# Decoder block on one core: output gating moved from GpSimd to VectorE, roots issued earlier, the keys' square sums four at a time, and another order around the first two query tiles

## The chip, the cores and the metric

One core of a Trainium2 chip runs the whole program. The core has TensorE (PE; its weight loads are shown as PEld), VectorE (DVE), ScalarE (ACT), GpSimd (POOL) and SyncE (SP, which here only issues DMAs). The metric is the device time of one execution in microseconds. The kernel before takes 427.34 us, the median of 2 runs (427.18 and 427.5).

## The reference, cut to what matters

A decoder layer on x of 16 sequences x 64 tokens x 256 features: a chunked linear attention that learns at test time (16 heads of 16), a cross attention (16 heads of 128), and a feed-forward layer with 8-bit rounding. Each is added to its input and normalised. All that the change touches is in the first two:

```
# first attention, four chunks of 16 tokens, one after the other
kh = ki @ S;  kh_hat = (kh - mean) * rsqrt(var + 1e-6)
g = w * kh_hat + b - (vi - ki);  v_new = centred(g * w) * rstd
qh = qi @ S - tril(qi ki^T) * eta @ v_new
o = qi + (w * normed(qh) + b);   S = S - (ki * eta)^T @ v_new
# gate and norm of its output
og = o * sigmoid(x @ Wg1 @ Wg2);  og = og * rsqrt(mean(og*og) + 1e-6)
x1 = layernorm(x + (og * norm_w) @ Wo)
# cross attention
q = rmsnorm(x1 @ XWq) * gq;  k = rmsnorm(ctx @ XWk) * gk
x2 = layernorm(x1 + softmax(q k^T / sqrt(128)) (ctx @ XWv) @ XWo)
```

## The kernel before, in words

The program is written engine by engine, each with its own list, and semaphores tie the lists together. The order within an engine is the order in which the Python text calls the functions; no scheduler touches it. It has three stages.

**Preparation**, to about 56 us: loads, projections, quantised weights.

**Four chunks**, 56 to 183 us. Everything of the first attention lies as two halves `h` of 16 groups each. In each chunk `c` TensorE runs six bursts of 64 small matmuls on 32x32 tiles: `state_products(c, 0)` and `(c, 1)` (L562, keys and queries times the state), `scores_ttt(c + 1, 0)` and `(c + 1, 1)` (L554), `own_terms(c, 0)` and `(c, 1)` (L572, the output and the state's increase). Chunk 0 has no state products, chunk 3 no scores. VectorE works for half 0 and then for half 1: `state_read` (L1194 to L1197, variance of kh), `chain` (L1217 to L1237, from the root of the variance to the four pieces of `ub`, which `own_terms` multiplies), and then for both halves `after_own_terms` (L1247 to L1255, reads the output and adds to the state, on which the next chunk's state products wait). Square roots are ScalarE's (`root_of`, L919). A normalised output then takes four passes on GpSimd (`out_gated`, L1497 to L1501), a square on ScalarE (`gated_square`, L931), a sum, a root and a reciprocal, a scaling on GpSimd (`out_scaled`, L1505) and a transpose on VectorE (`out_c`, L1273). For the last chunk VectorE does all of it, after the last `own_terms`.

Between the bursts lie 32 **key units** of the cross attention (`keys`, counts in `KEY_PLACES`): a 128x512 product (L535) on TensorE in bank 6 or 7, on ScalarE a square (L909) and a scaled copy (L913) of it, and on TensorE a sum of the squares over partitions (`key_sum`, L525) by a one-hot 128x32 operand, which puts each head's row into its own place of bank 5. After every second unit two sums are made, for an even and an odd head. Units 0 to 15 are the first half of the sequences, units 16 to 31 the second. ScalarE takes the root of each half (L900), SP turns the rows through DRAM (L359, L362), VectorE inverts (L1279), SP writes them out (L366) and reads them back, spread over partitions, as `rkb` (L374), by which the scores are multiplied.

**Pipeline over eight tiles** of 128 tokens, from 183 us: in step `i` TensorE does the queries of tile `i` (`q_quarter` 0 to 3, L628), the sum of their squares (L644), scores (L671), for tile `i - 1` the transposed probabilities (`p_transpose`, L662), the context (L686) and its output (L694), for tile `i - 2` and `i - 3` the feed-forward layer, and for tile `i + 2` the first attention's output projection (`ttt_out`, L737). VectorE and GpSimd normalise it (L1369, L1333, L1334, GpSimd's L1523 and L1524, L1339), TensorE transposes it (L745) and ScalarE copies it to `x1t` (L1015). ScalarE's `exp_p` (L1029) is the softmax's exponential; for tile 0 VectorE, for later ones GpSimd scales before and after it.

## Time and profile before

| | us |
|---|---|
| median of 2 runs | 427.34 |
| profiled execution | 431.24 |
| its span, first to last instruction | 429.4 |
| TensorE busy | 363.6 |
| VectorE busy | 263.6 |
| ScalarE busy | 190.8 |
| GpSimd busy | 123.3 |

The profiled execution's own time is 431.24 us, its span 429.4 us. Times in rows count from the span's start. "Idle before" of an instruction names the instruction that ended the wait; "issue" means that the engine waited for nothing that the profile shows. A row of matmuls in 32-bit floats counts two records for each matmul of the program, and as many weight loads.

### The profile page before, as it was taken

The page shows a single profiled execution, that of the slowest core. Times are in us where ns is not written, and L with a number is a line of the kernel's source. Part 1 is how long each engine was busy: PE and PEld are TensorE (multiplying, and loading weights), DVE is VectorE, ACT ScalarE, POOL GpSimd, SP SyncE. Part 2 cuts the span into 40 slices and gives each one's busy share as a digit, 9 for nine tenths or more (in the row PEclk, how much of TensorE's full clock was granted, in tenths as well). Part 3 has the DMA queues.
Part 4 walks back from the last instruction along what each step waited for, and adds up shares of the span by engine and source line. Part 5 has one row for each costly group of instructions (what it writes and reads, how often), then busy time and mean ns, then how long its engine had stood idle before and what let it go on. Part 6 is the DMA issues. An engine that isn't in the chain of part 4 may idle for free.

```text
span 429.4 us, 11505 instructions
## 1 busy us (share of the span) xinstructions
PE 363.6 (85%) x5050; PEld 247.9 (58%) x5050; DVE 263.6 (61%) x494; ACT 190.8 (44%) x352; POOL 123.3 (29%) x132
## 2 busy tenths in 40 slices
PE   3999979779968828279799999999999999988942
PEld 3444845334434303169669788796877969673711
DVE  1579936479998694731615385674847657493464
ACT  3035954454625214304452655555565655653120
POOL 3032792004041040110206152351534416052001
PEclk9999979997979685759899999999999999996775
DMA  8991000000043000390101010010202000000000
GB/s 256 243 372 26 1 3 5 5 3 3 8 152 101 7 0 2 86 172 2 49 2 50 2 50 2 22 42 12 51 2 61 3 14 0 14 2 12 2 0 24
DMA packets 17632, 19.98 MB, mean 47 GB/s; under 512 B 3360, under 2 KB 15024, under 8 KB 17328
## 3 DMA queue, kind: packets, MB, share of 16 engines
q1 hardware_dynamic: 17552, 19.24, 16.6%
q8 instruction: 40, 0.66, 0.6%
q14 instruction: 8, 0.07, 0.0%
q10 hardware_dynamic: 32, 0.02, 0.0%
...
## 4 chain that ended last, share of the span: by engine, by line
PE 73%; DVE 9%; ACT 6%; issue 5%; POOL 4%; DMA 1%; SPq 1%; POOLq 0%; DVEq 0%; ACTq 0%
PE ps L628 14%; PE ps L694 12%; PE ps L535 8%; PE ps L686 5%; PE ps L446 5%; PE ps L525 4%; PE ps L671 4%; PE ps L572 3%; PE ps L713 3%; PE ps L554 3%; PE ps L644 2%; PE ps L737 2%; PE ps L562 2%; PE ps L731 1%; PE ps L662 1%
## 5 line engine op out<-in xcount | busy, mean ns | idle before, releaser
L628 PEld LDWEIGHTS ps<-x1t,xwq 128*128 128x128 f32 x512 | 63.1, 202 | 10.2 <-issue 5.3
L628 PE MATMUL ps<-x1t,xwq 128*128 128x128 f32 x512 | 66.0, 288 | 3.4 <-ACT qsq L988 2.5
L694 PE MATMUL ps<-mvo,cxp 128*128 128x256 f32 x256 | 60.0, 390 | 0.1
L694 PEld LDWEIGHTS ps<-mvo,cxp 128*128 128x128 f32 x256 | 48.9, 195 | 7.1 <-issue 0.7
L535 PE MATMUL ps<-ctxt,xwk 128*128 128x512 f32 x64 | 40.4, 739 | 2.4 <-issue 2.2
L909 ACT ACTIVATE ksq<-ps 128x512 f32<-128x512 f32 x32 | 19.0, 593 | 42.6 <-PE ps L525 31.2
L981 ACT ACTIVATE qt<-ps 128x512 f32<-128x512 f32 x32 | 19.1, 596 | 40.2 <-PE ps L628 40.2
L1523 POOL TENSOR_SCALAR rstd<-mv 128x1 f32<-128x1 f32 x24 | 5.2, 218 | 109.2 <-DVE mv L1334 109.2
L525 PE MATMUL ps<-ksq,onehot 128*32 128x512 f32 x64 | 22.9, 720 | 8.6 <-ACT ksq L909 8.6
L686 PE MATMUL ps<-pt,ctx 64*128 64x512 f32 x64 | 24.8, 702 | 0.0
L1536 POOL TENSOR_TENSOR rq<-rq,mhalf 128x16 f32<-128x16 f32 x8 | 23.3, 2908 | 0.7
L1024 ACT ACTIVATE cxp<-ps 128x512 f32<-128x512 f32 x32 | 18.1, 607 | 11.6 <-PE ps L686 11.5
L913 ACT ACTIVATE kt<-ps,gks 128x512 f32<-128x512 f32 x32 | 21.8, 682 | 0.0
L1381 DVE TENSOR_TENSOR gs<-ps,s 128x352 f32<-128x352 f32 x16 | 8.4, 525 | 21.1 <-PE ps L713 21.1
L988 ACT ACTIVATE qsq<-ps 128x512 f32<-128x512 f32 x32 | 19.0, 594 | 3.8 <-PE ps L644 3.8
L671 PEld LDWEIGHTS ps<-kt,qt 128*64 128x64 f32 x512 | 16.2, 138 | 7.6 <-ACT qt L981 5.3
L1339 DVE TENSOR_SCALAR x<-rr,mv,rstd 128x256 f32<-128x256 f32 x16 | 6.6, 413 | 22.5 <-POOL rstd L1524 22.5
L554 PE MATMUL ps<-kq,kb 32*32 32x16 f32 x1024 | 11.9, 185 | 9.9 <-issue 8.9
L554 PEld LDWEIGHTS ps<-kq,kb 32*32 32x32 f32 x1024 | 10.7, 112 | 16.0 <-issue 15.0
L1497 POOL TENSOR_TENSOR oR<-qhR,ors 128x512 f32<-128x512 f32 x3 | 3.2, 1057 | 57.5 <-DVE ors L1264 57.5
L535 PEld LDWEIGHTS ps<-ctxt,xwk 128*128 128x128 f32 x64 | 11.7, 216 | 12.4 <-issue 7.9
L1542 POOL TENSOR_TENSOR pr<-pr,rsm 128x1024 f32<-128x1024 f32 x7 | 13.3, 1902 | 19.0 <-DVE rsm L1409 19.0
...
## 6 DMA issues: line engine op xcount, KB each, us to landing
rkb<-kscale SPq DMA_DIRECT2D x16, 256.0 KB, 4.1
...
```

What stands on the lines that cost most here:

```text
L446: last = mm(bank(bk), w[:, k * D + hh * P:k * D + (hh + 1) * P], xt[:, k * B * T + half * BANK:k * B * T + (half + 1) * BANK], start=k == ...
L525: mm(bank(5)[rows, :], onehot[:, at:at + 32], ksq[:, (n % 2) * BANK:(n % 2 + 1) * BANK], start=h < 2, stop=h >= XH - 2).then_inc(sem("k_su ...
L535: mm(bank(6 + n % 2), xwk[:, h * XD:(h + 1) * XD], ctxt[:, half * BANK:(half + 1) * BANK], start=True, stop=True)\
L554: last = mm(ps[part, 4 * BANK + g * C:4 * BANK + (g + 1) * C], kb[part, g * 32:(g + 1) * 32], kq[part, col:col + C], start=True, stop=True)
L628: last = mm(bank(n % 2, P, t * P), xwq[qn][:, k * BANK + t * P:k * BANK + (t + 1) * P], x1t[:, (i % 2) * D + k * P:(i % 2) * D + (k + 1) * ...
L671: last = mm(ps[b2 * T:(b2 + 1) * T, 4 * BANK + h * T:4 * BANK + (h + 1) * T], qt[:, h * P + b2 * T:h * P + (b2 + 1) * T], kt[:, (i * XH + ...
L686: turn_done(mm(bank(bk), ctx2[rows, b * CD:(b + 1) * CD], pt[rows, :].rearrange("p (h q) -> p h q", q=P)[:, :, b2 * T:(b2 + 1) * T], start ...
L694: last = mm(bank(6 + turn_of[("y", i, 0)] % 2, D), cxp[:, h * P:(h + 1) * P], mvo[:, h * D:(h + 1) * D], start=h == 0, stop=h == XH - 1)
L909: A(ksq[:, (n % 2) * BANK:(n % 2 + 1) * BANK], bank(6 + n % 2), ACT.Square).then_inc(sem("k_squared"), 1)
L913: A(o, bank(6 + n % 2).rearrange("p (i t) -> p i t", t=P), ACT.Copy, scale=gks[:, 1:2]).then_inc(sem("key_emptied"), 1)
L981: A(qt[:, qn * BANK:(qn + 1) * BANK], bank(n % 2), ACT.Copy).then_inc(sem("q_copied"), 1)
L1536: GP.tensor_tensor(rq[:, :], rq[:, :], mhalf[:, :], ALU.pow).then_inc(sem("rq_ready"), 1)
```

## The change

- **Sums of the key squares.** Units now alternate between the halves (`unit_of`): four following units are two heads of each half, whose sums lie in the four column groups of the array. Every fourth unit four sums are made together, out of four `ksq` buffers instead of two. There is one root (of all 128 rows) after unit 31, one pass through DRAM and one reciprocal.
- **Output gating.** GpSimd now only prepares, in all four chunks, `qbR * sgR` and `sgR * w`, after VectorE's chains of chunk 0. VectorE does `out_normed` between `chain(c, 1)` and `after_own_terms(c, 0)`, `out_gated(c - 1)` before `after_own_terms(c, 1)`, and the last scaling inside `out_c` in the next chunk.
- **ScalarE's order.** A root at the start of the chunks brings its table in. `state_root(c, 0)` and the last chunk's `output_root` stand ahead of the key units, `gated_square` behind the second last group of them.
- **TensorE's order in a chunk.** `own_terms(c, 0)` stands ahead of `scores_ttt(c + 1, 1)`; in chunk 3 three key units move behind it.
- **Pipeline.** `ttt_out(i + 2)` stands ahead of `p_transpose` and `ffn_down`. Around tile 1 the square sums, query quarter 3 and the first scores come earlier; on ScalarE `exp_p(0)` stands behind the first query quarter of tile 1 instead of ahead of it. The first two norms, and tile 0's query norm, take a root on ScalarE and a reciprocal on VectorE instead of a power on GpSimd.

```diff
+        def unit_of(n):
+            return n % 2, n // 4 * 2 + n % 4 // 2
...
         # SP
-            roots_to_rows(0)
             sp.wait_ge(sem("mg_done"), 2 * 2)
             load_xwq(0)
             load_x()
-            scales_out(0)
             sp.wait_ge(sem("og_ready"), 2)
             load_xwq(1)
             load_xwq(2)
+            roots_to_rows(0)
             roots_to_rows(1)
             sp.wait_ge(sem("mg_done"), 2 * NCH)
             load_xwq(3)
             sp.wait_ge(sem("k_summed"), NKU)
+            scales_out(0)
             scale_rows(0)
...
         # TensorE
-                if n >= 2 and n % 2 == 0:
-                    key_sum(n - 2)
-                    key_sum(n - 1)
+                if n >= 4 and n % 4 == 0:
+                    for m in range(n - 4, n):
+                        key_sum(m)
...
                     scores_ttt(c + 1, 0)
                     keys(next(places))
+                own_terms(c, 0)
+                if c < NCH - 1:
+                    keys(next(places))
                     scores_ttt(c + 1, 1)
-                keys(next(places))
-                own_terms(c, 0)
                 keys(next(places))
                 own_terms(c, 1)
...
                     q_quarter(i, 2)
+                if i == 1:
+                    square_sums(i, 0)
+                    q_quarter(i, 3)
+                if nxt2:
+                    ttt_out(i + 2)
                 if prev:
                     p_transpose(i - 1)
                 if last3:
                     ffn_down(i - 3)
-                if cur:
+                if cur and i != 1:
                     square_sums(i, 0)
-                if nxt2:
-                    ttt_out(i + 2)
...
         # ScalarE
-                    if n >= 2:
-                        act.wait_ge(sem("k_summed"), n - 1)
+                    if n >= 4:
+                        act.wait_ge(sem("k_summed"), n - 3)
...
+            A(eps_t[:, 2:3], eps_t[:, 1:2], ACT.Sqrt)
             for c in range(NCH):
...
+                state_root(c, 0)
+                if c >= 2:
+                    output_root(2 * c - 2)
                 output_square(c - 1)
                 keys(places[0])
-                state_root(c, 0)
                 if c < NCH - 1:
                     k_blocks(c + 1)
                 keys(places[1])
...
+                keys(places[-2])
                 gated_square(c - 1)
-                keys(places[-2])
-                output_root(2 * c)
                 keys(places[-1])
+            output_root(2 * NCH - 2)
             key_unit(next(units))
...
+                if nxt2 and i < 0:
+                    first_roots(i + 2)
                 if cur:
                     q_quarter(i, 0)
+                    if i == 1:
+                        exp_p(0)
                     q_quarter(i, 1)
...
         # VectorE
+            def out_normed():
+                step(V.tensor_tensor(groups(oR[:, :], DH), groups(qhR[:, :], DH), spread(ors[:, :], G, DH), ALU.mult))
+
+            def out_gated(c):
+                own = slice(c * CW, (c + 1) * CW)
+                dve.wait_ge(sem("out_terms"), 2 * c + 2)
+                step(V.tensor_tensor(oR[:, :], oR[:, :], sgR[:, own], ALU.mult))
+                V.tensor_tensor(oR[:, :], oR[:, :], qbR[:, own], ALU.add).then_inc(sem("og_ready"), 1)
...
             def out_c(c):
-                dve.wait_ge(sem("og_final"), c + 1)
+                step(V.tensor_tensor(groups(oR[:, :], DH), groups(oR[:, :], DH), spread(ors[:, :], G, DH), ALU.mult))
...
                 if c >= 2:
+                    output_inverse(2 * c - 2)
                     out_c(c - 2)
...
                 chain(c, 1)
                 if c >= 1:
-                    dve.wait_ge(sem("qh_used"), c)
-                if c == 2:
-                    key_scales(0)
+                    out_normed()
                 after_own_terms(c, 0)
                 if c >= 1:
-                    output_sums(2 * c)
+                    out_gated(c - 1)
                 after_own_terms(c, 1)
                 if c >= 1:
-                    output_inverse(2 * c)
+                    output_sums(2 * c)
...
         # GpSimd
-            for c in range(NCH - 1):
-                out_gated(c)
-                out_scaled(c)
+            pool.wait_ge(sem("ub_ready"), 4 * 2)
+            for c in range(NCH):
+                own = slice(c * CW, (c + 1) * CW)
+                GP.tensor_tensor(qbR[:, own], qbR[:, own], sgR[:, own], ALU.mult).then_inc(sem("out_terms"), 1)
+                pool.wait_ge(sem("out_terms"), 2 * c + 1)
+                GP.tensor_tensor(chunk4(sgR[:, own]), chunk4(sgR[:, own]), per_feature(wR[:, :]), ALU.mult).then_inc(sem("out_terms"), 1)
```

Three places show how this moves instructions. The first is TensorE from the first scores of chunk 1 on (L554, now L561, are scores; L572, now L579, own terms; L562, now L569, state products; L535, now L542, key products; L525, now L533, their sums). Before:

```order
L554 MATMUL ps<-kq,kb 32x16 x64
L535 MATMUL ps<-ctxt,xwk 128x512
L525 MATMUL ps<-ksq,onehot 32x512 x2
L554 MATMUL ps<-kq,kb 32x16 x64
L535 MATMUL ps<-ctxt,xwk 128x512 x2
L525 MATMUL ps<-ksq,onehot 32x512 x2
L572 MATMUL ps<-ak,ub 32x48 x64
L535 MATMUL ps<-ctxt,xwk 128x512 x2
L525 MATMUL ps<-ksq,onehot 32x512 x2
L572 MATMUL ps<-ak,ub 32x48 x64
```

and now:

```order
L561 MATMUL ps<-kq,kb 32x16 x64
L542 MATMUL ps<-ctxt,xwk 128x512
L579 MATMUL ps<-ak,ub 32x48 x64
L542 MATMUL ps<-ctxt,xwk 128x512 x2
L533 MATMUL ps<-ksq_129,onehot 32x512
L533 MATMUL ps<-ksq_130,onehot 32x512
L533 MATMUL ps<-ksq_131,onehot 32x512
L533 MATMUL ps<-ksq_74,onehot 32x512
L561 MATMUL ps<-kq,kb 32x16 x64
L542 MATMUL ps<-ctxt,xwk 128x512 x2
L579 MATMUL ps<-ak,ub 32x48 x64
```

The first own terms moved ahead of the second scores, and four sums, each from its own buffer, stand where there had been three pairs, one pair in each place.

The second is VectorE at the end of chunk 1, from the last pieces of `ub` to the first state read of chunk 2. Before:

```order
L1237 TENSOR_SCALAR ub<-us__111,mask_h 128x8x16 x2
L1247 STREAM_TRANSPOSE qhR<-ps 128x256
L1254 STREAM_TRANSPOSE sup<-ps 128x512
L1255 TENSOR_TENSOR st<-st,sup 128x512
L1260 TENSOR_REDUCE ovs<-osq 128x32
L1247 STREAM_TRANSPOSE qhR<-ps 128x256
L1254 STREAM_TRANSPOSE sup<-ps 128x512
L1255 TENSOR_TENSOR st<-st,sup 128x512
L1264 RECIPROCAL ors<-osd 128x32
L1194 STREAM_TRANSPOSE khR<-ps 128x256
```

and now:

```order
L1260 TENSOR_SCALAR ub<-us__111,mask_h 128x8x16 x2
L1295 TENSOR_TENSOR oR<-qhR,ors 128x512
L1270 STREAM_TRANSPOSE qhR<-ps 128x256
L1277 STREAM_TRANSPOSE sup<-ps 128x512
L1278 TENSOR_TENSOR st<-st,sup 128x512
L1300 TENSOR_TENSOR oR<-oR,sgR 128x512
L1301 TENSOR_TENSOR oR<-oR,qbR 128x512
L1270 STREAM_TRANSPOSE qhR<-ps 128x256
L1277 STREAM_TRANSPOSE sup<-ps 128x512
L1278 TENSOR_TENSOR st<-st,sup 128x512
L1283 TENSOR_REDUCE ovs<-osq 128x32
L1217 STREAM_TRANSPOSE khR<-ps 128x256
```

Three operations of 128x512 (L1295, L1300, L1301) came in; the reciprocal L1264 moved to later.

The third is ScalarE in chunk 3, from the root of the output variance on. Before:

```order
L919 ACTIVATE osd<-ovs,eps_t 128x32
L919 ACTIVATE sdc<-vs,eps_t 128x16
L931 ACTIVATE osq<-oR 128x512
L909 ACTIVATE ksq<-ps 128x512
L913 ACTIVATE kt<-ps,gks 128x4x128
L909 ACTIVATE ksq<-ps 128x512
L913 ACTIVATE kt<-ps,gks 128x4x128
L909 ACTIVATE ksq<-ps 128x512
L913 ACTIVATE kt<-ps,gks 128x4x128
L919 ACTIVATE osd<-ovs,eps_t 128x32
```

and now, from the second of three units on that had stood behind the square of `oR`:

```order
L916 ACTIVATE ksq_129<-ps 128x512
L918 ACTIVATE kt<-ps,gks 128x4x128
L916 ACTIVATE ksq_130<-ps 128x512
L918 ACTIVATE kt<-ps,gks 128x4x128
L937 ACTIVATE osq<-oR 128x512
L916 ACTIVATE ksq_131<-ps 128x512
L918 ACTIVATE kt<-ps,gks 128x4x128
L916 ACTIVATE ksq_74<-ps 128x512
L918 ACTIVATE kt<-ps,gks 128x4x128
L925 ACTIVATE osd<-ovs,eps_t 128x32
L921 ACTIVATE krow<-ps,eps_t 128x512
```

The square of `oR` (L931, now L937), which waits for the gated output, moved behind units 27 to 29, and the last output root now follows the last unit.

## Rows read from the trace of the kernel before

**Rows 1.** The page: the chain that ended last, by engine.
```profile
PE 73%; DVE 9%; ACT 6%; issue 5%; POOL 4%; DMA 1%; SPq 1%; POOLq 0%; DVEq 0%; ACTq 0%
```

**Rows 2.** Windows: start:end, length, busy PE, PEld, DVE, ACT, POOL, granted clock, DMA share, GB/s.
```profile
81.05:111.24 30.19, 24.14 (x801) 12.21 (x802) 24.53 (x52) 13.86 (x26) 5.12 (x5) 0.89 0.01 3
...
111.24:141.87 30.63, 23.05 (x801) 11.96 (x801) 25.87 (x54) 13.02 (x25) 7.07 (x6) 0.86 0.31 93
...
141.87:173.80 31.93, 23.10 (x418) 8.59 (x420) 21.59 (x48) 10.71 (x21) 5.03 (x4) 0.71 0.01 2
...
173.80:182.90 9.10, 0.94 (x5) 0.03 (x2) 8.06 (x14) 1.34 (x4) 1.38 (x1) 0.72 0.46 109
...
254.30:375.00 120.70, 120.70 (x1135) 96.98 (x1133) 74.25 (x152) 68.59 (x125) 43.21 (x44) 1.00 0.07 20
```

**Rows 3.** Timeline (start us, us, engine, line, operation), chunk 3.
```profile
147.93 0.42 DVE L1219 TENSOR_TENSOR gwx<-xh,w2R 128x256 f32<-128x256 f32 x1
...
155.84 1.06 POOL L1497 TENSOR_TENSOR oR<-qhR,ors 128x512 f32<-128x512 f32 x1 [16.16 <-DVE ors L1264]
...
157.21 1.37 DVE L1219 TENSOR_TENSOR gwx<-xh,w2R 128x256 f32<-128x256 f32 x1
...
161.14 0.63 ACT L931 ACTIVATE osq<-oR 128x512 f32<-128x512 f32 x1 [5.56 <-POOL oR L1501]
...
162.30 1.92 PE L525 MATMUL ps<-ksq,onehot 128*32 128x512 f32 x2 [8.57 <-ACT ksq L909]
```

**Rows 4.** Timeline, start of chunk 1.
```profile
87.86 0.31 ACT L919 ACTIVATE sdc<-vs,eps_t 128x16 f32<-128x16 f32 x1
...
88.20 0.25 DVE L1217 RECIPROCAL rs<-sdc 128x16 f32<-128x16 f32 x1 [4.06 <-ACT sdc L919]
...
93.70 0.48 DVE L1237 TENSOR_SCALAR ub<-us__111,mask_h 128x128 f32<-128x128 f32 x2
```

**Rows 5.** Timeline, TensorE alone: key product and sums, and tiled sums in tile 0.
```profile
83.18 1.12 PE L535 MATMUL ps<-ctxt,xwk 128*128 128x512 f32 x2 [2.17 <-issue]
...
84.23 1.05 PE L525 MATMUL ps<-ksq,onehot 128*32 128x512 f32 x4
...
141.76 2.08 PE L535 MATMUL ps<-ctxt,xwk 128*128 128x512 f32 x2
...
197.43 0.64 PE L644 MATMUL ps<-qsq,onehot 128*32 128x128 f32 x16
...
198.97 1.95 PE L628 MATMUL ps<-x1t,xwq 128*128 128x128 f32 x16
```

**Rows 6.** The chain that ended last, in order of time: start us, us, what.
```profile
92.03 1.38 issue
...
95.82 1.32 issue
...
121.05 4.21 issue
```

**Rows 7.** Groups by line, 80 to 220 us (last columns: busy us, mean ns).
```profile
L1311 DVE TENSOR_TENSOR oR<-qhR,ors 128x512 f32<-128x512 f32 x1 | 0.7, 692 | 0.1
...
L913 ACT ACTIVATE kt<-ps,gks 128x512 f32<-128x512 f32 x25 | 17.0, 682 | 0.0
```

**Rows 8.** Timeline, the first tiles of the last stage.
```profile
188.79 0.38 ACT L1015 ACTIVATE x1t<-ps 128x256 f32<-128x256 f32 x1 [7.83 <-PE ps L745]
...
188.96 0.18 DVE L1334 BATCH_NORM_AGGREGATE mv<-st 128x2 f32<-128x6 f32 x1
...
203.76 1.23 DVE L1391 TENSOR_TENSOR pr<-ps,rkb 128x1024 f32<-128x1024 f32 x1 [2.08 <-PE ps L671]
...
209.06 1.06 ACT L1029 ACTIVATE pr<-pr 128x1024 f32<-128x1024 f32 x1 [2.87 <-DVE pr L1398]
...
211.23 3.17 PE L628 MATMUL ps<-x1t,xwq 128*128 128x128 f32 x16 [2.46 <-ACT qsq L988]
```

**Rows 9.** The page, DMA issues: count, KB each, median us from issue to landing.
```profile
rkb<-kscale SPq DMA_DIRECT2D x16, 256.0 KB, 4.1
```

133 lines of the change are left out of this document (65 added, 68 removed).

## The prediction

> **What bounds the kernel now.** I read the page first. Its chain runs 73% through TensorE, and nothing else has more than 9% [rows 1]. The windows say where that is a real bound. From 254 to 375 us TensorE is busy for 120.70 of 120.70 us at the full clock [rows 2]. Work taken from other engines is worth nothing there, and a microsecond gained earlier arrives at the end as a microsecond. The four chunks are another matter. From one state read of half 0 to the next, chunks 1 and 2 take 30.19 and 30.63 us, and chunk 3 takes 31.93 us to the end of its last own terms. TensorE is busy 24.14, 23.05 and 23.10 us of these, VectorE 24.53, 25.87 and 21.59 us, the clock between 0.71 and 0.89 [rows 2]. So in each chunk the two engines wait for one another, and the question is which waits go.
>
> The timeline of chunk 3 shows the largest. VectorE's L1219 takes 0.42 us alone and 1.37 us while GpSimd gates (L1497 to L1501) [rows 3]. Then ScalarE's square of `oR` waits 5.56 us for GpSimd, the squares of the keys stand behind it, and TensorE idles 8.57 us for a key square, with own terms queued behind its sums [rows 3]. In chunk 1 the root of half 0's variance is ready at 88.17 (87.86 + 0.31), and VectorE has idled 4.06 us for it [rows 4].
>
> **The change, part by part.** Unless said otherwise, positions are in the time of before.
>
> *VectorE's work in a chunk.* Four operations of `chain` (L1218, L1219, L1221, L1222) run in step with four passes of GpSimd, once in each chunk. Three of them lose 1.37 - 0.42 = 0.95 us each [rows 3], and the first, which starts with the shorter pass of 1.06 us [rows 3], some 0.85: 3.7 us a chunk. GpSimd now has no passes there, since its eight preparing passes start behind chunk 0's chains and at about 1.4 us each (pass and gap) end near 81, before the next chain. New on VectorE are passes of 128x512 at 0.69 us [rows 7]: three in chunk 1 (2.1 us), four in chunk 2 (2.8), and in chunk 3, up to the last own terms, two (1.4). VectorE's busy time becomes 24.5 - 3.7 + 2.1 = 22.9, 25.9 - 3.7 + 2.8 = 25.0, and 21.6 - 3.7 + 1.4 = 19.3 us. To this come the gaps between dependent instructions and the wait for the root of the output sums, together about 2 us a chunk (one undisturbed chain takes from 88.20 to 94.18, 5.98 us [rows 4]). In chunk 3 VectorE also stands still for a part of the last own terms, 0.7 us. That makes 24.9, 27.0 and 22.0 us, if nothing else stops VectorE.
>
> *What else could stop it.* The root of half 0 now stands ahead of the key units, and its table is loaded in ScalarE's idle time before the chunks. Behind the variance VectorE has 1.9 us of transposing and masking anyway, so the 4.06 us go. The square of `oR` waits for VectorE's gating and stands behind three more key units, so TensorE's 8.57 us go.
>
> *The key sums.* A pair of sums (four records) takes 1.05 us, one key product (two records) 1.12 us [rows 5]: a pair costs what one matmul of its length costs, hence the two run side by side. Four side by side are shown by the tiled sums of the last stage: 16 records of 128 columns in 0.64 us, against 1.95 us for 16 untiled ones [rows 5]. I take 1.05 us for four, so sixteen pairs become eight fours, 8 x 1.05 = 8.4 us less TensorE work (twice that at half clock). The bounds are 0.64/1.95 of four plain matmuls of 1.12 us, 1.47 us, which would save 5.0 us, and four in series, 4.5 us, which would add 8 x 4.5 - 16 x 1.05 = 19.2 us. The skill's page "TensorE: Matmul & The Clock Gate" (Part 3, What overlaps and what doesn't) says that a weight load overlaps a running matmul only in another row group; four column groups share their rows, and by that rule the series value would stand. The rows speak against it, but it is a rival below.
>
> *How much of that shows.* Little. TensorE pauses inside bursts of small matmuls with "issue" as the reason, 1.38 us at 92.03 and 4.21 us at 121.05, the latter while x and query weights are loading [rows 6]. Counting records between the pauses, they come after each 256 more instructions (one burst of 64 products is 256 records), and TensorE goes on behind two following ones at 93.41 and 97.14, 3.7 us apart [rows 6]. Six bursts a chunk then cost at least 6.3 x 3.7 = 23 us whatever lies between them. So with shorter sums TensorE waits longer for instructions, ends a chunk after 23 to 26 us at full clock, and is just ahead of VectorE. The skill's page "Runtime: NRT & Kernel Launch" (Instruction fetch mechanics) calls a crossing of such a boundary mostly hidden. Were it so, TensorE would only be further ahead, and chunk 1 would begin 1 us earlier. The rows show it not hidden.
>
> *The sum of the chunks.* Chunk 0: own terms of half 0 come earlier, but the bursts now follow one another faster than their instructions, so its end stays, 0 (bounds -1 and +1). Chunks 1 to 3: 24.9 + 27.0 + 22.0 = 73.9 us against 30.2 + 30.6 + 31.9 = 92.7, -18.8 us. For stretches at half clock, where a key product takes 2.08 instead of 1.12 us [rows 5] and TensorE becomes the later one, I add 1.5 us (0 to 6).
>
> *The end of chunk 3* gets longer. Before, 9.1 us lie between the last own terms and the last transpose [rows 2], VectorE busy for 8.06. Now two key units and four sums come behind the own terms. ScalarE takes the root for chunk 2's output only after unit 31: two products at half clock 3.9 us, ScalarE's square and copy 1.2 (copy 0.68 [rows 7]), root 0.35, so VectorE inverts at +5.9; before, that was done when the own terms ended. Then follow a square and sum (1.4), the scaling and transpose of chunk 2 (1.4), reciprocal 0.3, and the nine steps of chunk 3 as before (5.8): 14.8 us, +5.7 us (+3.8 at full clock).
>
> *The first norms.* The powers go, 0.8 us, but ScalarE's list now has the root of the second tile ahead of the copy `x1t`. That copy ran at 188.79 while the second variance came at 189.14 [rows 8]. With both 0.75 us earlier and a root of 0.2 us between, `x1t` comes 0.1 us earlier than before: -0.1. GpSimd's power for tile 0's queries was under VectorE's own passes: 0.
>
> *Steps 0 and 1.* ScalarE took `exp_p(0)` at 209.06 and only then the first query quarter of tile 1, for which TensorE idled 2.46 us, and quarter 2 then took 3.17 us, against 1.95 for the like at full clock [rows 5, 8]. Now the quarter goes first, and the exponential starts 0.3 us later behind its table load. TensorE has quarters 0, 1, 2 without a stop, waits 0.9 us for the square of quarter 1, then has quarter 3 and the output projection to do while the probabilities are finished. I get the end of the scores of tile 1 3 us earlier: -3.0 (-1 to -4). In later steps TensorE has no idle time, so the new place of `ttt_out` gives 0.
>
> *Moved DMAs.* SP's list now writes the key roots only at the end of chunk 3, reads them, and issues the fourth query weights, `rkb` and the context behind. VectorE inverts them in step 0, behind the second tile's norm, whose variance comes at 189.14 [rows 8], so at about 191; a way out of some 2 us and 4.1 us for `rkb` [rows 9] make 198, and VectorE reads it at 203.76 [rows 8]: 5 us of cover, 0. The query and x loads no longer wait for half a pass of roots and go out at about 103, where instructions of TensorE may wait for them as at 121: 0 to 4 us, 0 taken, since state products are then up to date.
>
> The sum: -18.8 + 1.5 + 5.7 - 0.1 - 3.0 = -14.7 us, from the profiled execution's 431.24 us to 416.5. The median of the runs is 3.9 us lower, so 427.34 - 14.7 = 412.6; I say **412.5 us**.
>
> **The rivals.**
>
> *TensorE becomes the bound in chunks 1 and 2.* For it: at half clock a chunk is 8 x 2.0 + 2 x 2.0 + 6 x 1.8 = 31 us, as long as now, and the clock is 0.86 to 0.89 there with more work. Against it: full clock for most of it. Then only chunk 3 gains (31.9 to 22.0), -9.9 + 5.7 - 3.1 = -7 us: 420. Chance 0.2.
>
> *The fours run in series*, the rule above. Two fours a chunk add 2 x (4.5 - 2 x 1.05) = 4.8 us, of which the instruction waits hide a half; three chunks give +7: 420. Chance 0.05.
>
> *Slower.* With less work between bursts TensorE pauses more and its clock stays at half through the chunks. TensorE then needs 31 + 31 + 27 us, and since VectorE's read of the last half and TensorE's state products no longer overlap, 3.8 us come at two chunk ends: 96.6 against 92.7, +3.9. With +5.7 for the end and -3.1 later, +6.5: 434. It decides once the clock of the chunks falls below about 0.6. Chance 0.06.
>
> *More than forecast.* The clock stays full, the end costs +3.8, the stall of step 1 gives 4: -20, 407. Chance 0.14.
>
> **How the numbers follow.** My case has 0.55. The range of 406 to 421 us takes in the first, second and fourth case, and leaves out the slower one and the tails. About 2%, 8.5 us, is what a measurement of this kernel tells from no change: below 418.8 lie my case (all but a tail) and the better one, above it the others. Faster 0.72, same 0.24, slower 0.04.
>
> **What would show it.** In the profile after: the second product of `chain` (now L1242) never over 0.5 us, at its longest and not on average; eight fours of eight records at about 1.1 us (4.5 would prove the series); no wait of a key sum for ScalarE over 2 us; state reads of half 0 at intervals of 25 and 27 us; 14 to 15 us between the last own terms and the last transpose of `oR`; a clock above 0.8 in chunks 1 and 2; TensorE idle below 2 us about the start of tile 1. I am wrong if VectorE waits for state products or own terms for over 3 us a chunk, or if `rkb` comes later than the scores of tile 0.

## The result: 6% faster, below the forecast range

The changed kernel takes 403.17 us, the median of 11 runs (400.61 to 408.73); the kernel before took 429.44 us beside it (median of 10 runs, 427.04 to 434.01). The ratio is 0.939, 95% interval [0.936, 0.943]. Two later comparisons on other occasions gave 0.942 [0.936, 0.948] and 0.944 [0.937, 0.950]. Executions that lie over 1.5% above the fastest of the same kernel are left out of all ratios, not of the medians. I had forecast 412.5 us in a range of 406 to 421. The direction was right and the size was not: I forecast a gain of 14.7 us, and between profiled executions the kernel gained 27.3 us of span (429.4 to 402.1), between medians 24 to 26. The time lies below the range, so the forecast was wrong.

The page of the changed kernel, chain of what ended last, by engine:

```profile
PE 64%; DVE 19%; ACT 7%; issue 4%; POOL 2%; DMA 1%; SPq 1%; POOLq 0%; ACTq 0%; DVEq 0%
```

VectorE's share has doubled (9% to 19%) and TensorE's has fallen (73% to 64%), against [rows 1]. The windows of the changed kernel, columns as in [rows 2]; the first three are chunks 1, 2 and 3 (from one state read of half 0 to the next, the third to the end of the last own terms), the fourth is the end of chunk 3:

```profile
82.35:109.00 26.65, 20.14 (x801) 11.10 (x801) 22.71 (x54) 12.15 (x23) 0.00 (x0) 1.00 0.10 26
109.00:134.95 25.95, 21.49 (x802) 11.63 (x802) 24.27 (x57) 12.36 (x24) 0.00 (x0) 0.93 0.18 54
134.95:155.63 20.68, 13.94 (x412) 6.85 (x411) 19.31 (x51) 8.28 (x17) 0.00 (x0) 0.83 0.11 38
155.63:168.90 13.27, 4.28 (x13) 1.03 (x12) 10.57 (x18) 4.30 (x9) 0.00 (x0) 0.77 0.19 51
```

In chunks 1 to 3 VectorE is now busy for 22.71 of 26.65, 24.27 of 25.95 and 19.31 of 20.68 us; before it was 24.53 of 30.19, 25.87 of 30.63 and 21.59 of 31.93 [rows 2]. GpSimd does nothing there (x0). So VectorE's work shrank only by 1.6 to 2.3 us a chunk; most of what went are its waits, and the chunk is now nearly as long as VectorE's list with the gaps between its instructions. Waits of 0.4 to 1.2 us are left. TensorE, which needed 23 to 24 us, needs 20.14, 21.49 and 13.94.

The table gives the lengths of the stretches in each profile, in us. "To first scores" runs from the last transpose of chunk 3 to VectorE's first read of scores; "step 1" to its second read; "steps 2 to 5" to the sixth; "tail" from the eighth to the end of the span. The last three columns are experiments told below.

| stretch | before | changed | gating alone | GpSimd passes | sums in pairs |
|---|---|---|---|---|---|
| preparation | 56.1 | 57.8 | 56.3 | 57.9 | 59.1 |
| chunk 0 | 25.0 | 24.5 | 25.0 | 23.4 | 24.9 |
| chunk 1 | 30.2 | 26.7 | 31.1 | 27.4 | 28.8 |
| chunk 2 | 30.6 | 25.9 | 27.6 | 28.1 | 25.9 |
| chunk 3 | 31.9 | 20.7 | 22.4 | 24.0 | 21.3 |
| its end | 9.1 | 13.2 | 12.3 | 14.4 | 15.9 |
| to first scores | 20.9 | 18.0 | 19.3 | 19.6 | 19.4 |
| step 1 | 21.4 | 17.8 | 21.5 | 17.8 | 17.8 |
| steps 2 to 5 | 103.1 | 100.0 | 103.1 | 100.0 | 100.0 |
| steps 6, 7 | 48.7 | 48.7 | 48.7 | 48.7 | 48.7 |
| tail | 52.4 | 48.8 | 48.6 | 52.4 | 48.9 |

Between before and changed, by stretch: +1.8 (preparation, whose instructions did not change), -0.5, -3.5, -4.7, -11.2, +4.1, -2.9, -3.6, -3.1, 0, -3.6, together -27.2 us. Three of these I had put at zero: steps 2 to 5, nearly all of the way to the first scores, and the tail.

### The profile page after: what moved, and what is told of

Its sections match the earlier page's. It is cut to its first block, busy times and chain, and to the rows that moved or that the text cites. A ratio compares the mean times of both kernels' runs of the same rounds, so it can differ in the third digit from the quotient of the medians.

```text
span 402.1 us, 11509 instructions
## 1 busy us (share of the span) xinstructions
PE 339.8 (84%) x5050; PEld 239.1 (59%) x5050; DVE 259.8 (65%) x508; ACT 190.6 (47%) x354; POOL 107.4 (27%) x117
## 4 chain that ended last, share of the span: by engine, by line
PE 64%; DVE 19%; ACT 7%; issue 4%; POOL 2%; DMA 1%; SPq 1%; POOLq 0%; ACTq 0%; DVEq 0%
PE ps L636 14%; PE ps L702 12%; PE ps L454 6%; PE ps L694 4%; PE ps L542 4%; PE ps L679 4%; PE ps L721 3%; PE ps L652 2%; PE ps L561 2%; PE ps L745 2%; PE ps L670 2%; PE ps L579 2%; PE ps L739 2%; DMA wg<-in_L_attn_Wg_dram 1%; PE ps L661 1%
## 5 line engine op out<-in xcount | busy, mean ns | idle before, releaser
L636 PEld LDWEIGHTS ps<-x1t,xwq 128*128 128x128 f32 x512 | 59.2, 192 | 7.8 <-issue 4.9
L636 PE MATMUL ps<-x1t,xwq 128*128 128x128 f32 x512 | 62.1, 278 | 1.8 <-ACT x1t L1026 1.8
L702 PE MATMUL ps<-mvo,cxp 128*128 128x256 f32 x256 | 58.2, 382 | 0.4 <-DVE gs L1414 0.4
L542 PE MATMUL ps<-ctxt,xwk 128*128 128x512 f32 x64 | 38.6, 717 | 0.0
L990 ACT ACTIVATE qt<-ps 128x512 f32<-128x512 f32 x32 | 19.1, 597 | 34.6 <-PE ps L636 34.6
L916 ACT ACTIVATE ksq<-ps 128x512 f32<-128x512 f32 x32 | 19.0, 594 | 30.6 <-PE ps L542 21.6
L579 PEld LDWEIGHTS ps<-ak,ub 32*32 32x32 f32 x1024 | 12.2, 110 | 15.7 <-issue 15.7
L1414 DVE TENSOR_TENSOR gs<-ps,s 128x352 f32<-128x352 f32 x16 | 8.4, 525 | 19.9 <-PE ps L721 19.9
L579 PE MATMUL ps<-ak,ub 32*32 32x48 f32 (+1 forms) x1024 | 13.8, 200 | 8.9 <-DVE ub L1260 5.6
L1557 POOL TENSOR_TENSOR rq<-rq,mhalf 128x16 f32<-128x16 f32 x7 | 20.4, 2908 | 0.6
L694 PE MATMUL ps<-pt,ctx 64*128 64x512 f32 x64 | 19.7, 639 | 0.7 <-ACT pt L1016 0.7
L679 PE MATMUL ps<-kt,qt 128*64 128x64 f32 x512 | 18.4, 225 | 0.0
L745 PE MATMUL ps<-wo,ogt 128*128 128x256 f32 x32 | 10.0, 448 | 9.0 <-DVE ogt L1307 9.0
L542 PEld LDWEIGHTS ps<-ctxt,xwk 128*128 128x128 f32 x64 | 11.8, 214 | 8.7 <-issue 7.8
```

Of the source, the lines that this page charges most:

```text
L542: mm(bank(6 + n % 2), xwk[:, h * XD:(h + 1) * XD], ctxt[:, half * BANK:(half + 1) * BANK], start=True, stop=True)\
L579: last = mm(ps[part, g * GW + C:g * GW + C + w], ub[part, g * 32:(g + 1) * 32], ak[part, g * (C + 32):g * (C + 32) + w], start=c == 0 and ...
L636: last = mm(bank(n % 2, P, t * P), xwq[qn][:, k * BANK + t * P:k * BANK + (t + 1) * P], x1t[:, (i % 2) * D + k * P:(i % 2) * D + (k + 1) * ...
L679: last = mm(ps[b2 * T:(b2 + 1) * T, 4 * BANK + h * T:4 * BANK + (h + 1) * T], qt[:, h * P + b2 * T:h * P + (b2 + 1) * T], kt[:, (i * XH + ...
L694: turn_done(mm(bank(bk), ctx2[rows, b * CD:(b + 1) * CD], pt[rows, :].rearrange("p (h q) -> p h q", q=P)[:, :, b2 * T:(b2 + 1) * T], start ...
L702: last = mm(bank(6 + turn_of[("y", i, 0)] % 2, D), cxp[:, h * P:(h + 1) * P], mvo[:, h * D:(h + 1) * D], start=h == 0, stop=h == XH - 1)
```

## The experiments

"Slower" and "faster" count in us of the median against the changed kernel measured in the same comparison where there is one, else by the ratio to the kernel before. The kernel before itself scattered between 424 and 439 us in the comparisons (with one execution of 929 us), so small differences are read from the traces. There steps 2 to 7 come out alike to 0.03 us wherever their order is the same. Other stretches scatter. With the changed order chunk 1 begins between 79.8 and 84.5 us and takes 25.0 to 26.7 us. Chunk 3 of the kernel before took 31.9 us in its own profile, at a granted clock of 0.70, and 28.7 us at 0.84 in the profile of the first experiment below, which leaves the chunks as they were. A gain that is read against one profile of the kernel before holds such scatter.

### The output projection's place

The edit in TensorE's list; VectorE's reads and the turns of the two banks follow it:

```diff
+                if nxt2:
+                    ttt_out(i + 2)
                 if prev:
                     p_transpose(i - 1)
                 if last3:
                     ffn_down(i - 3)
                 if cur:
                     square_sums(i, 0)
-                if nxt2:
-                    ttt_out(i + 2)
```

Put into the kernel before, alone:

> The kernel before with one thing moved: the output projection of tile i + 2 stands ahead of the transposed probabilities on TensorE, VectorE reads its result first, and it takes its turn of the two banks first. Theory A (a wait hidden in the modelled busy time of the context sums): the first pair of context sums falls from 1.78 us to about 1.15 us in each step that has a projection, 0.77 us a step, six steps: 4 to 5 us faster (ratio 0.989 to 0.991). Rival, my prediction's step: TensorE has no idle time there, so nothing changes (ratio 1.000 within 0.002).

Undone in the changed kernel:

> The changed kernel with only the output projection of tile i + 2 put back behind the square sums (bank turns and VectorE's order with it). Theory A: 4 to 5 us slower than the changed kernel, ratio to the kernel before 0.949 to 0.951, the first pair of context sums 1.78 us again. Rival: as the changed kernel, 0.939.

Alone it took 418.85 us, ratio 0.985 [0.980, 0.991]; undone, 406.37 us, ratio 0.956 [0.951, 0.961]. In the traces steps 2 to 5 take 99.97 us with the move and 103.10 without it, in both kernels alike: 3.1 us, 0.82 in step 2 and 0.77 in each of the three behind it. Step 1 of the kernel before also fell, from 21.4 to 19.1 us: 0.6 of it is the same wait, 1.7 are two groups that had run at half clock (quarter 2 took 3.17 us in [rows 8] and 2.02 here, the transposes behind it 1.58 and 1.04). In the changed kernel it is otherwise: with the projection put back step 1 takes 17.49 us, with it moved 17.81. Under the new order around tile 1 the move gives nothing in step 1 and costs 0.3 us. Theory A holds in mechanism; in the kernel before its steps come to 3.7 us, less than the 4 to 5 I wrote; the rival, which is the step of my forecast, falls. The timeline of the kernel before shows the hidden wait, one step (start us, us, engine, line, operation, idle before and releaser):

```profile
292.00 1.13 PE L737 MATMUL ps<-wo,ogt 128*128 128x256 f32 x4
293.06 1.78 PE L686 MATMUL ps<-pt,ctx 64*128 64x512 f32 x4
293.24 0.42 DVE L1369 TENSOR_TENSOR rw<-ps,xn 128x256 f32<-128x256 f32 x1 [1.28 <-PE ps L737]
...
293.71 0.29 PEld L686 LDWEIGHTS ps<-pt,ctx 64*128 64x128 f32 x2 [0.36 <-DVE rw L1369]
...
296.86 1.13 PE L686 MATMUL ps<-pt,ctx 64*128 64x512 f32 x4
```

and of the changed kernel:

```profile
267.62 1.03 PE L745 MATMUL ps<-wo,ogt 128*128 128x256 f32 x4
...
270.78 1.21 PE L694 MATMUL ps<-pt,ctx 64*128 64x512 f32 x4
```

The first pair of context sums (L686) takes 1.78 us, the second pair, with the same four records, 1.13. Two banks go round among the results of this stage. The projection had one of them, the second context sum wanted it, and its weight load at 293.71 waits for VectorE's read L1369, which ends at 293.66. Now the projection lies 3 us ahead and the pair takes 1.21 us.

### The end of chunk 3 and the clock

> The changed kernel with eight more key-sized products on TensorE, into a bank that nobody reads, in the 9 us in which it waits for the end of chunk 3. Theory B (the clock of the output projection and of tile 0's queries follows what TensorE did in the stretch before): TensorE is at full clock from about 169 us on, the first projections take under 2.2 us instead of 3.78, 1.5 to 2.5 us faster than the changed kernel (ratio to the kernel before 0.934 to 0.936), provided the products end before the last transpose. Rival (the clock falls for another reason than idle time): the same as the changed kernel or up to 1 us slower.

```diff
+            pe.wait_ge(sem("qh_read"), 2 * NCH)
+            for _ in range(8):
+                mm(bank(3), xwk[:, 0:XD], xwk[:, 0:BANK], start=True, stop=True)
             pe.wait_ge(sem("o_feat"), NCH)
```

403.53 us, ratio 0.951 [0.946, 0.956], where 0.934 to 0.936 was expected: no gain. TensorE's timeline:

```profile
157.91 7.13 PE L758 MATMUL ps<-xwk 128*128 128x512 f32 x16
166.97 1.99 PE L745 MATMUL ps<-wo,ogt 128*128 128x256 f32 x8 [1.93 <-DVE ogt L1310]
...
172.08 7.16 PE L636 MATMUL ps<-x1t,xwq 128*128 128x128 f32 x48 [1.30 <-ACT x1t L1029]
```

Half of theory B holds. Behind the eight products the first projections take 1.99 us; without them they take 3.78 us in both kernels. But behind the next waits (1.38 and 1.30 us) the clock falls to half, and the queries of tile 0 take 7.16 us instead of the 5.62 of the changed kernel's profile. In this profile the gain is handed back, and the way to the first scores takes 18.6 us, within the 18.0 to 20.9 us without the products.

### Sums in pairs

> The changed kernel with the key sums made two at a time, after every second unit; order of units, buffers and everything else as changed. The two of a pair lie in two column groups. By my prediction a pair costs TensorE what a four costs, 1.05 us at full clock, so 8.4 us more TensorE work in the chunks; VectorE is the later engine there, so little shows: 0 to 2 us in the chunks, plus the half-clock stretches, in all 0 to 3 us slower than the changed kernel. Rival (TensorE decides in the chunks after all): 6 to 9 us slower.

```diff
-                if n >= 4 and n % 4 == 0:
-                    for m in range(n - 4, n):
+                if n >= 2 and n % 2 == 0:
+                    for m in range(n - 2, n):
                         key_sum(m)
```

408.69 us, ratio 0.960 [0.953, 0.967]; in that comparison the kernel with the eight products, as fast as the changed kernel is in others, took 403.53, ratio 0.951. So 4 to 5 us, by the ratios and by the medians. The table shows where, though its profile is of the longest of four executions (412.22 us): chunk 1 is 2 to 3.5 us longer than the 25.3 to 26.7 us of the profiles with fours (VectorE waits 3.44 us for own terms in it), and the end of chunk 3 is 2.7 us longer; chunk 2 does not move. My case of 0 to 3 us is too low by 1 to 2, the rival of 6 to 9 us too high: VectorE decides in chunk 2, and TensorE's pairs show in chunk 1 and behind chunk 3. Four sums cost what two did; the changed kernel has:

```profile
98.06 1.06 PE L533 MATMUL ps<-ksq,onehot 128*32 128x512 f32 x8
```

Eight records take 1.06 us; before, four took 1.05 [rows 5].

### The root of half 0

> The changed kernel with the root of half 0's variance behind the first key unit of a chunk again. My prediction's reading: VectorE waits for that root, 4 us in chunk 1 as before, less in the others; 4 to 8 us slower than the changed kernel. Rival (VectorE's wait is made up by TensorE's pauses for instructions, which TensorE has anyway): 0 to 2 us slower.

```diff
-                state_root(c, 0)
                 if c >= 2:
                     output_root(2 * c - 2)
                 output_square(c - 1)
                 keys(places[0])
+                state_root(c, 0)
```

403.98 us against 403.33 for the changed kernel beside it; ratios 0.949 [0.943, 0.955] and 0.942 [0.936, 0.948]. Chunks 1, 2 and 3 take 25.78, 25.90 and 20.68 us, against 25.82, 25.90 and 20.68 with the early root in the profile beside it. The rival holds, though for another reason than it gave. ScalarE and VectorE, start of chunk 1, with the root late again:

```profile
83.55 0.60 ACT L916 ACTIVATE ksq<-ps 128x512 f32<-128x512 f32 x1 [2.79 <-PE ps L533]
84.04 0.68 ACT L918 ACTIVATE kt<-ps,gks 128x512 f32<-128x512 f32 x1
...
84.61 0.31 ACT L925 ACTIVATE sdc<-vs,eps_t 128x16 f32<-128x16 f32 x1
...
84.95 0.25 DVE L1240 RECIPROCAL rs<-sdc 128x16 f32<-128x16 f32 x1 [0.40 <-ACT sdc L925]
```

VectorE waits 0.40 us, not the 4.06 of [rows 4]. The same place with the gating alone moved (a kernel told below):

```profile
83.96 1.12 PE L535 MATMUL ps<-ctxt,xwk 128*128 128x512 f32 x2 [2.72 <-issue]
85.02 1.54 PE L525 MATMUL ps<-ksq,onehot 128*32 128x512 f32 x4
...
86.64 0.60 ACT L909 ACTIVATE ksq<-ps 128x512 f32<-128x512 f32 x1 [5.40 <-PE ps L525]
87.13 0.68 ACT L913 ACTIVATE kt<-ps,gks 128x512 f32<-128x512 f32 x1
87.83 1.28 ACT L919 ACT_TABLE_LOAD   x1
...
89.46 0.25 DVE L1217 RECIPROCAL rs<-sdc 128x16 f32<-128x16 f32 x1 [5.09 <-ACT sdc L919]
```

The root's place cost so much because the key unit ahead of it had a wait of its own, 5.40 us: a pause of TensorE of 2.72 us ahead of the product, and then the sums L525, which ScalarE must see done before it may square into one of two `ksq` buffers. The load of the root's table adds 1.28 us. In the changed kernel the unit's wait is 2.79 us, there is no load at this place, and the root's place is worth nothing. Which of the four buffers, the other rhythm of the bursts and the early table did most was not tried. Nor was the early root alone in the kernel before, where ScalarE idles 4.10 us ahead of the unit (before 85.38); there it may well remove the wait by itself.

### The order around tile 1

> The changed kernel with the special order around tile 1 undone on TensorE and ScalarE (the exponential of tile 0 ahead of the first query quarter of tile 1, square sums, quarter 3 and first scores in their usual places); the projection stays moved. My prediction: 3 us slower than the changed kernel (1 to 4). Since the kernel before with the projection alone moved already had this step 2.3 us shorter, the rival is 1.3 us slower, with the step from the first to the second score read at 19.1 us instead of 17.8.

```diff
-                    if i == 1:
-                        exp_p(0)
...
-                if cur and i > 0:
+                if cur:
                     exp_p(i)
```

407.95 us against 403.33, 4.6 us slower; ratio 0.958 [0.952, 0.963]. Step 1 takes 20.69 us instead of 17.81, 2.9 us; the rest lies in stretches that scatter from run to run. My forecast's term holds, and the rival, 1.3 us, holds in part. TensorE in step 1, this kernel:

```profile
189.24 3.84 PE L636 MATMUL ps<-x1t,xwq 128*128 128x128 f32 x32 [0.47 <-ACT x1t L1026]
...
195.49 3.02 PE L636 MATMUL ps<-x1t,xwq 128*128 128x128 f32 x16 [2.41 <-ACT qsq L997]
...
198.31 1.73 PE L745 MATMUL ps<-wo,ogt 128*128 128x256 f32 x4
```

Behind the wait of 2.41 us the third quarter takes 3.02 us and the projection 1.73. In the kernel before with the projection alone moved, the same wait (2.46 us) is followed by 2.02 and 1.03 us, and the step takes 19.08 us. So with the projection moved the order is worth 1.3 us, and it spares a fall of the clock worth 1.6 us that comes behind the wait in some executions and not in others (granted clock of the step 0.92 here, 1.00 there). With the projection in its old place the order takes step 1 from 21.41 to 17.49 us, 3.9 us (before, and the projection put back in the changed kernel): alone it removes the whole stall.

### The square of the gated output

> The changed kernel with the square of the gated output ahead of the second last group of key units on ScalarE, as it stood before. Theory: with the gating on VectorE this square can start only after VectorE has gated, behind its chain; the units queued behind it hold TensorE's last own terms. 3 us more in each of chunks 1 and 2 and 6 us more in chunk 3: 9 to 12 us slower than the changed kernel. Rival (key units have slack): under 3 us slower.

```diff
+                gated_square(c - 1)
                 keys(places[-2])
-                gated_square(c - 1)
```

415.17 us against 403.33, 11.8 us slower; ratio 0.973 [0.967, 0.979]. Chunks 1, 2 and 3 take 26.56, 28.90 and 28.01 us, so 0.7, 3.0 and 7.3 us more than in the profile beside it, where I expected 3, 3 and 6. ScalarE, TensorE and VectorE in chunk 3:

```profile
158.68 0.63 ACT L937 ACTIVATE osq<-oR 128x512 f32<-128x512 f32 x1 [8.61 <-DVE oR L1301]
...
159.84 1.92 PE L533 MATMUL ps<-ksq,onehot 128*32 128x512 f32 x2 [5.38 <-ACT ksq L916]
...
165.11 0.45 DVE L1270 STREAM_TRANSPOSE qhR<-ps 128x256 f32<-128x256 f32 x1 [6.46 <-PE ps L579]
```

It is the stall of [rows 3] once more, with VectorE in GpSimd's place: ScalarE waits 8.61 us for the gated output, TensorE 5.38 for a key square behind it, VectorE 6.46 for the own terms behind that. Moving the gating without moving the square would have kept it.

### Passes on GpSimd

> The changed kernel with work added on GpSimd that nobody waits for: in chunks 1 to 3, from the reciprocal of the output's root on, six multiplications of 128x344 (a constant times itself, into an unused place), where the gating stood before; the fourth-stage key scales wait for their end, which costs nothing. My prediction: products of VectorE's chain run in step with them, 3.7 us a chunk, and VectorE sets the chunks: 9 to 11 us slower than the changed kernel, chunk 2 at 29 to 30 us instead of 25.9. Rival (GpSimd slows only some, or VectorE has slack): under 4 us slower.

```diff
+            for c in range(NCH - 1):
+                pool.wait_ge(sem("ors_ready"), 2 * c + 1)
+                for _ in range(6):
+                    step(GP.tensor_tensor(scratch[:, :], s1[:, 0:344], s1[:, 0:344], ALU.mult))
```

411.79 us, ratio 0.966 [0.961, 0.971], against 0.942 for the changed kernel in its own comparisons: 8 to 9 us slower (its profile's span is 8.4 us longer than that of the changed kernel's profile with the same tail, 413.7 and 405.3). VectorE and GpSimd in chunk 2:

```profile
122.14 5.19 POOL L1541 TENSOR_TENSOR scratch<-s 128x344 f32<-128x344 f32 x6 [24.02 <-DVE ors L1289]
122.31 0.86 DVE L1243 TENSOR_TENSOR xh<-khR,rs 128x256 f32<-128x256 f32 x1
123.21 0.87 DVE L1244 TENSOR_TENSOR gwx<-xh,w2R 128x256 f32<-128x256 f32 x1
124.11 0.86 DVE L1246 TENSOR_TENSOR gwx<-gwx,pR 128x256 f32<-128x256 f32 x1
125.01 0.86 DVE L1247 TENSOR_TENSOR gwx<-gwx,xh 128x256 f32<-128x256 f32 x1
125.91 0.61 DVE L1248 TENSOR_TENSOR rn<-rs,negeta 128x16 f32<-128x16 f32 x1
```

One product of VectorE for each pass of GpSimd, at the pass's pace of 0.86 us instead of 0.42 to 0.43. Four times 0.44 and once 0.44 for L1248 make 2.2 us, and chunk 2 is 28.13 instead of 25.90 us, 2.2 us: what VectorE loses, the chunk loses. The step "one product runs in time with one pass" and the reading "VectorE sets the chunks" both hold. The 3.7 us a chunk belong to longer passes (1.37 us, [rows 3]) than these, so my expectation of 29 to 30 us for chunk 2 was too high and the total just under my 9 to 11.

### Own terms late

> The changed kernel with TensorE's old order in a chunk: the second scores of the next chunk and a key unit stand ahead of the first own terms, in chunk 3 three units. Theory (VectorE sets the chunks and its chain of half 1 covers the earlier place of own terms): 0 to 2 us slower than the changed kernel. Rival: the state of the next chunk comes later by a burst of scores and a key product, 3 us, in each chunk: 6 to 9 us slower, chunk 2 at 28 to 29 us.

```diff
-                own_terms(c, 0)
                 if c < NCH - 1:
-                    keys(next(places))
                     scores_ttt(c + 1, 1)
                 keys(next(places))
+                own_terms(c, 0)
+                keys(next(places))
                 own_terms(c, 1)
```

406.02 us, ratio 0.953 [0.948, 0.959]. Chunk 1 takes 27.35 us, chunk 2 25.91, chunk 3 24.06 and its end 10.76, the last two together 34.8 against 33.9. That is 1.6 us more than in the changed kernel's first profile, and up to 3 more than in those with a shorter chunk 1. But this profile is of the shortest of four executions (403.32 us). The median is 3 us above the 403 of the changed kernel elsewhere, and the ratio is 0.009 to 0.014 above that kernel's, 4 to 6 us, so the theory's 0 to 2 us is too low. The rival of 6 to 9 us falls: chunk 2, which it had at 28 to 29 us, did not move.

### The gating alone

> The kernel before with the gating alone moved to VectorE, and what it needs: ScalarE squares the gated output behind the second last group of key units, its root and reciprocal follow there. Pairs of sums, TensorE's order, the late root, the pipeline and the key roots in two halves stay. If VectorE sets the chunks, most of the chunks' gain must be here: chunks 1 to 3 at 26 to 28, 27 to 28 and 24 to 26 us (to the last read of own terms) instead of 30.2, 30.6 and 31.9, 11 to 15 us faster than the kernel before, ratio 0.965 to 0.975. Rival (TensorE's pairs and order decide once the gating is gone): 5 to 8 us faster.

```diff
+                if c >= 1:
+                    out_normed()
                 after_own_terms(c, 0)
+                if c >= 1:
+                    out_gated(c - 1)
                 after_own_terms(c, 1)
...
         # ScalarE
-                gated_square(c - 1)
                 keys(places[-2])
+                gated_square(c - 1)
                 output_root(2 * c)
```

417.97 us, ratio 0.978 [0.970, 0.985], some 10 us faster than before. The table has its chunks: 31.1, 27.6 and 22.4 us and an end of 12.3: 11.6 us less in the chunks and 3.2 more behind them. Chunk 2 came out as expected. Chunk 3 was shorter, 22.9 us to the last read of own terms where I had 24 to 26. Chunk 1 did not gain: VectorE is busy 1.4 us less there and waits longer, 1.0 us of it for the late root (5.09 us, shown above, against 4.06). With 10 us the total lies between the 11 to 15 I expected and the rival's 5 to 8. Set against the kernel before's profile the gating gives 8.4 us of the stretch from chunk 1 to the end of chunk 3; set against the other profile of these chunks (28.7 us for chunk 3) 4.9. The fours, buffers, table load and order give 6.8 us more, 4.4 of it in chunk 1.

### A version that beats both

Three additions to the changed kernel were tried. The end of chunk 3, in ScalarE's list and in VectorE's:

```diff
                 gated_square(c - 1)
-                keys(places[-1])
-            output_root(2 * NCH - 2)
+                if c < NCH - 1:
+                    keys(places[-1])
+            keys(1)
+            output_root(2 * NCH - 2)
+            keys(1)
...
-            output_inverse(2 * NCH - 2)
             dve.wait_ge(sem("qh_read"), 2 * NCH)
-            mean_square(qhR[:, :])
+            dve.wait_ge(sem("ovs_ready"), 2 * NCH - 2)
+            step(V.tensor_tensor(osq[:, :], qhR[:, :], qhR[:, :], ALU.mult))
+            output_inverse(2 * NCH - 2)
+            V.tensor_reduce(ovs[:, :], groups(osq[:, :], DH), AX.X, ALU.add).then_inc(sem("ovs_ready"), 1)
```

and products on TensorE that nobody reads, first in the tail alone, then with the new end, and last also ahead of the first projections (seven) and ahead of tile 0's queries (one). Those of the tail:

```diff
+                    if i == NT + 2:
+                        warm(3)
                     h_transpose(i - 3)
...
+                    if i == NT:
+                        warm(2)
                     p_transpose(i - 1)
...
+                    if i == NT + 1:
+                        warm(1)
                     x_transpose_q(i - 2)
```

> The changed kernel with six key-sized products of TensorE into a bank that nobody reads, in the stretches behind the last score read in which TensorE waits: two ahead of the transposed probabilities of tile 7, one ahead of its quantised input, three ahead of its hidden layer. Theory (the clock falls in the tail because TensorE waits): the tail shrinks from 48.8 or 52.4 us to 46 to 47.5 us, and the long one no longer comes up: median 1.5 to 4 us below the changed kernel. Rival (the clock falls all the same, or the products stand in the way): no change or up to 1.5 us slower.

> The changed kernel with the six products in the tail and with the end of chunk 3 reordered: ScalarE takes the root for chunk 2's output between the last two key units instead of behind them, and VectorE squares the last output before it waits for that root. Expected from the trace of the changed kernel: the root 0.9 us earlier, the square 0.7 us out of the path, so the end of chunk 3 falls from 12.2 to about 10.7 us; with the tail 3 to 5 us below the changed kernel, ratio to the kernel before 0.93. Rival: the end of chunk 3 is set by VectorE's own work, 0.7 us gained at most.

> The changed kernel unchanged, so that what is compared has it on the same chip. Expected: ratio to the kernel before as in the first comparison, 0.939, within its interval, or up to 0.95 if this chip treats the kernel before better. In the trace: the tail behind the last score read lasts 48.8 us as in three profiles of kernels with the moved projection (theory C: the shorter tail belongs to the move), or 50 to 52.5 us in some (rival: chance of the clock).

> The changed kernel once more, so that the next two are set against it on the same chip: ratio to the kernel before 0.939 to 0.943.

> The kernel with the end of chunk 3 reordered and six products in the tail, again, now beside the changed kernel. The end of chunk 3 at 10.7 us as before. If it beats the changed kernel, its median is 2 us lower or more and its fastest run 1.5 us lower; if tile 0's half clock eats the 1.5 us, under 1 us lower.

> The same with seven more key-sized products on TensorE while it waits for the end of chunk 3, and one while it waits for the first transposed tile. Theory (the clock of the first projections and of tile 0's queries follows TensorE's waiting ahead of them): the first projections take 2.0 us, the queries of tile 0 start and stay at full clock, and the way from the last transpose of chunk 3 to the first score read falls to 16 to 16.6 us, from 18 to 20.8: 1.5 to 4 us below best_2. Rival (eight products didn't do it before, since the clock fell once more ahead of the queries): as best_2 within 1 us.

The products in the tail alone: 401.24 us, ratio 0.940 [0.935, 0.945], with a tail of 48.5 us in its profile, not the 46 to 47.5 I expected; with the new end 401.07 us, ratio 0.940 [0.934, 0.945], where I had expected 0.93. In that comparison neither is shown to beat the changed kernel, which was not measured in it. In the last comparison the changed kernel took 402.85 us (0.944 [0.937, 0.950]), the new end with the tail's products 400.71 (0.940 [0.934, 0.946]), and all three 397.99 us (0.932 [0.926, 0.937]), in no run above 399.74 while the changed kernel was never below 400.89. So the new end with the tail's products is worth 2.1 us here, as expected, though the two ratios' intervals overlap, and the last eight products 2.7 us more, within the 1.5 to 4 expected. TensorE in the fastest one:

```profile
159.33 6.28 PE L762 MATMUL ps<-xwk 128*128 128x512 f32 x14
166.63 1.99 PE L745 MATMUL ps<-wo,ogt 128*128 128x256 f32 x8 [1.03 <-DVE ogt L1327]
170.00 0.44 PE L757 MATMUL ps<-ident,xn 128*128 128x128 f32 x2 [1.38 <-DVE xn L1392]
170.28 1.02 PE L822 MATMUL ps<-ogt,wo 128*128 128x512 f32 x2
171.74 5.62 PE L636 MATMUL ps<-x1t,xwq 128*128 128x128 f32 x48 [0.44 <-ACT x1t L1046]
```

The queries of tile 0 take 5.62 us, and the way to the first scores 17.05 us. In the profiles of the changed kernel and of its variants that leave this part alone, that way took 18.0 to 20.9 us, by how long the clock stayed at half. The end of chunk 3 fell by 1.5 us as worked out (13.2 to 11.7). The tail was 46.5 us in two profiles with the products in it and 48.5 in two others, against 48.2 to 52.5 without.

The two repeats of the changed kernel settle theory C. One has a tail of 52.5 us, the other of 48.6, so the shorter tail does not belong to the moved projection. It is the time at half clock: in the first repeat's tail the clock stands at half from 365.2 to 378.9 us, in the second's from 366.3 to 369.7; in both it is at half again at the end, from 389 and from 386 us on.

## Why the forecast was wrong, step by step

- **"In later steps TensorE has no idle time, so the new place of `ttt_out` gives 0"**: this step failed. TensorE was shown busy all the time [rows 2], and a wait of 0.65 us stood inside a record's duration: the place is worth 3.1 us in steps 2 to 5, not 0, in every pair of profiles. In step 1 it gave 2.3 us in the kernel before, and cost 0.3 us under the new order.
- **The end of chunk 3, +5.7 us**: the mechanism was right, the term too large. It measured +4.1 us (13.2 against 9.1), near the +3.8 that I had put down for full clock. The way to VectorE's reciprocal was written as 5.9 us where its terms add to 5.45. And I had taken the last two key products at half clock, 3.9 us; they took 1.98 us for both:

```profile
155.56 1.98 PE L542 MATMUL ps<-ctxt,xwk 128*128 128x512 f32 x4
```

- **Chunks 1 to 3, -18.8 us, and +1.5 for half clock**: measured 26.7 + 25.9 + 20.7 = 73.3 us against 92.7, so -19.4, and the allowance was not needed. VectorE's busy time, on which this rested, was forecast at 22.9, 25.0 and 19.3 us and measured 22.71, 24.27 and 19.31. The close match of the total is in part luck: against the other profile of the old chunks, 89.1 us, the gain is 15.9 us, as chunk 3 of the kernel before scatters by 3.2 us with the clock. The parts were less exact than their sum. Chunk 1 was forecast at 24.9 and took 26.7 (25.0 to 26.6 in other profiles with its order), chunk 2 at 27.0 and took 25.9, chunk 3 at 22.0 and took 20.7.
- **"The 4.06 us go" because the root stands earlier**: the wait went, but the reason was not the one that counted. With the buffers, the early table and the new rhythm in place, the root's place is worth nothing. Whether the early root alone would have done it in the kernel before was not run. The forecast for chunk 1 needed the wait gone, by whichever means.
- **GpSimd and VectorE in step, 3.7 us a chunk**: confirmed in kind by the added passes. The second product of the chain is at 0.42 us throughout.
- **Four sums at once, 1.05 us**: right, 1.06. The rule of the Trainium skill, "TensorE: Matmul & The Clock Gate" (Part 3, What overlaps and what doesn't), is about weight loads, of which one overlaps a running matmul only in another row group. I had read from it four sums in series at 4.5 us. Eight records in four column groups that share their rows take 1.06 us, so the sums do not run in series here. The poor bound of 1.47 us for a four is excluded as well.
- **TensorE pauses for instructions, and the pauses stay**: right. The changed kernel's chain still has them, start us, us:

```profile
95.35 1.36 issue
...
107.08 1.45 issue
```

- **The first norms, -0.1**: the way to the copy `x1t` is 0.3 us shorter. **Tile 0, 0**: this failed by 2.6 us in the profile, of which 2.65 us are the three first quarters (8.27 before, 5.62 now). It is the clock: in repeats of the same kernel the way to the first scores was 19.6 and 18.0 us. Over thirteen profiles with the changed order and this part left alone it averages 19.4 us, over three with the old order 19.9, so most of the 2.9 us between the two profiles is chance.
- **Step 1, -3.0**: -3.6. The order alone, with the projection in its old place, gives 3.9 us (21.41 to 17.49), about 1.7 of it half clock behind TensorE's wait; the projection then takes 0.3 back. The cause was right, and the amount too small by 0.6 us.
- **Moved DMAs, 0**: nothing waits for them; VectorE's first read of scores follows TensorE's scores at once.
- **The tail, 0**: -3.6 us in the profiles, which is the clock's chance in both kernels and no effect of the change. The sum was made against a profiled execution with the long tail (431.24 us) and shifted to the median of two other runs by 3.9 us. **More than forecast**, the case nearest to the result: its own terms add to -19.1 us, not -20, so 408 rather than 407.

Set side by side, 14.7 us becomes 27.2 by: chunks 2.1, their end 1.6, way to the first scores 2.8, step 1 0.6, steps 2 to 5 3.1, tail 3.6, less 1.3 for a longer preparation and a shorter chunk 0. Between medians the gain is 24 to 26 us, 9 to 12 more than forecast. The runs pin down 3.1 us of that for the projection's place, 1.6 for the end of chunk 3 and 0.6 for step 1. The rest lies in stretches that scatter with the clock (chunks 1 and 3, the way to the first scores, the tail), and no run divides it further. The unknown costs I had taken at their slow end (half-clock products, an allowance for half clock, zeros where the bounds could have reached below), and they added up in one direction. The range had the same lean: its low end came from one case, "more than forecast", and not from the bounds of the terms.

What stays open: what decides how long the clock stays at half behind a wait. The lengths differ between executions of one kernel (3.4 or 13.7 us at the first fall in the tail). The early root, the four buffers, the first norms' roots and the moved DMAs were not tried one by one.
